# A wait behind each row scatter and output scatter on POOL, and one register for the scatters' bound

## The chip, the cores and the metric

The kernel runs on one core of one Trainium2 chip. The metric is the time of the program on the device in microseconds (us), the median of several runs. Engines are called as in the profile: PE is TensorE (PEld its weight loads), DVE VectorE, ACT ScalarE, POOL GpSimd, and SP the engine that issues plain transfers.

## The reference, cut to what matters

Eight sequences of 512 tokens of width 128 (4096 tokens) pass through a feed-forward layer with eight experts, a recurrent attention layer, and the same feed-forward layer again:

```python
x = x + 0.5 * ffn(layernorm(x))        # rms norm, nearest of 8 centroids picks the expert,
x = x + attn(layernorm(x))             #   y = (a * silu(g)) @ down_w[e], with a, g = x @ up_w[e]; plus its own input
x = x + 0.5 * ffn(layernorm(x))
```

Each token goes to one expert, so the tokens are sorted by expert before a feed-forward layer and put back in order behind it.

## The kernel before, in words

A tile is 128 tokens. 4096 tokens make 32 tiles; sorted by expert, with each expert's last tile filled up, they take 39 slots of 128 rows (SLOT_TILES). Each engine has its own instruction stream, written out by hand in one block per engine; the streams meet only at semaphores, which an engine raises behind an instruction and another (or the same) waits for.

The first feed-forward layer: POOL gathers the sorted tiles by indirect DMA (gather_x, L480), PE transposes, multiplies and transposes again, ACT and DVE copy and gate between PSUM and SBUF, and SP stores the results to a scratch in DRAM.

The attention layer goes over the eight batches in a pipeline. POOL gathers the first layer's results back (gather_y, L496), and for batch b forms the denominator (L512, L515) and the gated product (gated, L524 and L528), for which att_out on PE waits. As batches become ready, their normalised rows are scattered by expert into a scratch: scatter_rows(b) (L484 to L492) issues four indirect DMAs of 128 rows of 576 bytes each, without a wait between them. It first waits for the rows' positions (pos2, made by place on DVE, L898), for the rows (ACT, L739) and for two of their columns (DVE). In the loop of POOL (L542 to L554) scatter_rows(0), (1) and (2) stand between denominator and gated of the steps 7, 8 and 9; scatter_rows(3) to (7) follow behind the loop. The positions come in four groups of two batches, the last behind choose(1, 6, 8), ranks2(3) on PE and place(3).

The second feed-forward layer: SP loads the slots from the scratch (load_tile, L434) as the groups' scatters have landed (scattered[g]), with eight stores of empty rows (pad_tiles, L416) ahead of slot 17 (FIRST_LIST). PE runs, for each slot j, the up matmuls (L1312 to L1314), the down matmuls of slot j-4 (L1339), the transpose of slot j+2 (L1303) and the transposes of the hidden tile j-2 (L1328). ACT runs silu (L626), the copy of the transposed tile (L618), the copy of the hidden tile (L633) and the base rows (base_rows, L597). DVE runs the hidden product (L1012), the low part of the tile (L1003), and adds the result onto the base rows (L1020), which raises y_ready. Then scatter_out(j) on POOL (L500 to L506) sends the slot's 128 rows of 512 bytes to their tokens in the output; rows that belong to no token carry an index past the bound TOKENS - 1 and are dropped. There are 39 of these, behind all row scatters in POOL's stream. SP ends the program when all 39 have landed (out_stored, L443).

Of the kernel before, what the change touches and what calls it, by code (L numbers as in the profile page):

```python
# [34 lines left out]
P = 128  # L35
B, L, D = 8, 512, 128
E, HID = 8, 256
TOKENS = B * L
# [61 lines left out]
def macaron(nc, x_in, w_rkv, b_rkv, w_o, b_o, nu_log, gamma_log, ffn_scale, centroids, up_w, down_w, out):  # L100
# [12 lines left out]
    with ExitStack() as ctx:  # L113
        def sb(name, shape, dt=F32):
            return ctx.enter_context(nc.sbuf_tensor(name, shape, dt))
# [19 lines left out]
        in_tile = route_mem[:, slot_w:slot_w + tile_w].rearrange("p (s t) -> p s t", t=TILES)  # L135
        tok_id = route_mem[:, slot_w + tile_w:slot_w + 3 * tile_w].rearrange("p (s t) -> p s t", t=TILES)
        empty_row = sb("empty_row", [P, ROW_W])
        out_rows2 = rows_mem[:, :].rearrange("p (n d) -> p n d", d=D)
        out_rest = x_xn[:, SLOT_TILES * ROW_W:SLOT_TILES * ROW_W + 3 * D].rearrange("p (n d) -> p n d", d=D)
        up_raw = sb("up_raw", [P, E, 2 * HID])  # L140
# [101 lines left out]
        def out_buf(j):  # L242

            full = TILES * ROW_W // D
            return out_rows2[:, j, :] if j < full else out_rest[:, j - full, :]
# [115 lines left out]
        def xn_written(engine, f, b):  # L361

            if f == 0:
                engine.wait_ge(xn_act_ready, b + 1)
                engine.wait_ge(xn_pool_ready, b + 1)
            else:
                engine.wait_ge(xn_act_ready, B + b + 1)
# [78 lines left out]
        def _(pool):  # L446
            step = Counter(pool, const_made)
# [17 lines left out]
            step.mark(pool.iota(iota_j[:, :], [[0, 1]], base=0, channel_multiplier=1, **low))  # L465
            step.mark(pool.iota(offset[:, 0, :], [[REGION * P, E]], base=0, channel_multiplier=0, **low))
            step.after(step.mark(pool.memset(empty_row[:, :], 0.0)))
            pool.memset(empty_row[:, TOKEN:TOKEN + 1].bitcast(I32), TOKENS).then_inc(rows_filled, 1)
            for b in range(B):

# [8 lines left out]
            def gather_x(j):  # L479
                pool.indirect_dma_start(gathered[:, j % GATHER_BUFS, :], None, xn_dram,  # L480
                                        bass.IndirectOffsetOnAxis(ap=src_tok[:, j:j + 1], axis=0)
                                        ).then_inc(tile_gathered[j % GATHER_BUFS], 16)

            def scatter_rows(b):  # L484

                g = [b0 <= b < b1 for b0, b1 in GROUPS2].index(True)
                pool.wait_ge(pos2_ready, g + 1)
                xn_written(pool, 1, b)
                pool.wait_ge(ab_ready, 2 * (b + 1))
                for t in range(BT * b, BT * (b + 1)):  # L490
                    pool.indirect_dma_start(slot_dram, bass.IndirectOffsetOnAxis(ap=pos2[:, t:t + 1], axis=0),  # L491
                                            rows_out[:, t, :], None).then_inc(scattered[g], 16)  # L492

            def gather_y(t):

                pool.indirect_dma_start(xn[:, t, :], None, y_dram,  # L496
                                        bass.IndirectOffsetOnAxis(ap=pos_i[:, t:t + 1], axis=0)
                                        ).then_inc(y_gathered[t // BT], 16)

            def scatter_out(j):  # L500

                pool.wait_ge(y_ready, SLOT_TILES + j + 1)
                token = slot_rows2[:, j, TOKEN:TOKEN + 1].bitcast(I32)
                pool.indirect_dma_start(out_rows, bass.IndirectOffsetOnAxis(ap=token, axis=0),  # L504
                                        out_buf(j), None, bounds_check=TOKENS - 1,  # L505
                                        oob_is_err=False).then_inc(out_stored, 16)  # L506

            def denominator(b):

                pool.wait_ge(u_k_ready, b + 1)  # L510
                pool.wait_ge(ex_ready, b + 1)
                step.after(step.mark(pool.tensor_tensor(den[:, :], u_k[:, b % 2, :], gk[:, b % 2, :], ALU.add)))  # L512
                if b >= 2:
                    pool.wait_ge(inv_ready, b - 1)
                pool.tensor_tensor(den_r[:, b % 2, :], den[:, :], ex_r1[:, b % 2, :], ALU.mult).then_inc(den_ready, 1)  # L515
# [26 lines left out]
            for i in range(B + 2):  # L542
                if 2 <= i < B + 2:
                    denominator(i - 2)
                if i + Y_AHEAD < B:
                    for t in range(BT * (i + Y_AHEAD), BT * (i + Y_AHEAD + 1)):
                        gather_y(t)
                if i == 7:
                    pool.wait_ge(tokens_filled, 2)
                    scatter_rows(0)  # L550
                if i in (8, 9):
                    scatter_rows(i - 7)
                if 2 <= i < B + 2:
                    gated(i - 2)  # L554
            for b in range(3, B):
                scatter_rows(b)
            for j in range(SLOT_TILES):
                tile_here(pool, 1, j)
                scatter_out(j)
# [888 lines left out]
```

## Time and profile before

| | |
|---|---|
| median of 3 runs | 365.3 us (364.15 to 365.63) |
| the profiled execution | 366.13 us, span 364.4 us |
| granted TensorE clock, mean | 0.833 |
| busy, share of the span | PE 68%, PEld 52%, DVE 65%, ACT 51%, POOL 55% |
| the chain that ended last | PE 45%, DVE 28%, issue 11%, ACT 6%, POOL 4%, unknown queue 3%, DMA 2% |
| stages | first layer to about 120 us, attention to about 276 us, second layer to the end |

The span runs from the first to the last instruction of one profiled execution; the time of that execution is a little longer. Busy shares are averages over the three stages, each of which has its own limit. In a line of the timeline stand the start, the duration, the engine, the line of the code, the operation and what it writes and reads; in square brackets, the idle time of its engine just ahead of it and what ended that ("remote": something that the profile could not name; "issue": nothing that it shows). The span of an indirect DMA on POOL is that of its issue; its data moves later.

### The profile page before, as it was taken

How to read it: one execution, taken by the hardware profiler on the slowest of the kernel's cores; microseconds unless marked ns; L12 is line 12 of the kernel's file. 1: busy time of each engine (PE TensorE's matmuls, PEld its weight loads, DVE VectorE, ACT ScalarE, POOL GpSimd, SP SyncE). 2: the span in 40 equal slices, each digit the busy share in tenths (PEclk: the TensorE clock that was granted, in tenths of full speed). 3: DMA queues.
4: the chain of work that ended last, by engine and by line, in shares of the span. 5: the costliest groups of instructions: out<-in, count | busy, mean ns of one | idle time of the engine just before them, and what ended most of it. 6: DMA issues, size and time to landing. Idle time of an engine off the chain costs nothing.

```text
span 364.4 us, 5601 instructions
## 1 busy us (share of the span) xinstructions
PE 248.2 (68%) x1266; PEld 188.2 (52%) x1269; DVE 237.4 (65%) x755; ACT 185.0 (51%) x490; POOL 199.5 (55%) x211
## 2 busy tenths in 40 slices
PE   4990582999999255584595475673436887888982
PEld 3980442988888122143363253362323675777662
DVE  4868831455566263999999998999547253555451
ACT  2585133687886223436248267333226474676670
POOL 6430175465640375676785377688743554545556
PEclk9999997799999766666866866855558899989998
DMA  7892011233341221001101000001223344201100
GB/s 209 279 294 65 0 52 39 57 87 89 81 79 46 66 50 43 11 19 29 29 0 31 0 1 32 14 19 35 68 84 103 97 116 121 62 32 35 39 21 12
DMA packets 27880, 23.20 MB, mean 64 GB/s; under 512 B 4538, under 2 KB 24137, under 8 KB 27848
## 3 DMA queue, kind: packets, MB, share of 16 engines
q1 hardware_dynamic: 23304, 13.71, 13.2%
q0 software_dynamic: 4544, 9.12, 9.1%
q8 instruction: 13, 0.21, 0.2%
q14 instruction: 19, 0.16, 0.2%
HBM read 13.04 MB, written 10.23 MB: 64 GB/s over the span
## 4 chain that ended last, share of the span: by engine, by line
PE 45%; DVE 28%; issue 11%; ACT 6%; POOL 4%; another core or an unknown queue 3%; DMA 2%; ACTq 0%; POOLq 0%; DVEq 0%
PE y_ps L1339 9%; PE up_ps L1312 6%; PE ht_ps L1328 5%; PE up_ps L1314 5%; PE up_ps L1313 4%; DVE down_raw L1208 4%; PE tr L1303 3%; DVE rows_stats L772 3%; PE up_ps L1394 2%; PE tr L1243 2%; POOL x_xn L496 2%; PE y_ps L1257 2%; DVE rows_var L791 2%; PE up_ps L1257 2%
## 5 line engine op out<-in xcount | busy, mean ns | idle before, releaser
L1012 DVE TENSOR_TENSOR hid<-up_ps,silu 128x256 f32<-128x256 f32 x78 | 33.1, 425 | 52.4 <-ACT silu L626 31.5
L480 POOL DMA_INDIRECT gathered<-xn_scratch,src_tok x39 | 37.0, 948 | 47.0 <-DVE src_tok L994 22.9
L504 POOL DMA_INDIRECT out<-rows_mem,x_xn x36 | 35.4, 983 | 34.8 <-DVE rows_mem L1020 25.0
L1339 PEld LDWEIGHTS y_ps<-down_half,ht 128*128 128x128 f32 x312 | 46.4, 197 | 13.8 <-issue 8.8
L1339 PE MATMUL y_ps<-down_half,ht 128*128 x312 | 50.5, 285 | 2.8 <-issue 1.7
L1312 PE MATMUL up_ps<-up_hi,xt_hi 128*128 x78 | 39.4, 505 | 18.5 <-DVE xt_lo L1003 12.9
L496 POOL DMA_INDIRECT x_xn<-y_scratch,pos_i x32 | 32.8, 1025 | 25.7 <-DMA y_scratch<-y_out 16.8
L618 ACT ACTIVATE xt_hi<-tr,cols 128x128 fp32r<-128x128 f32 x78 | 28.7, 369 | 32.1 <-PE tr L1303 30.1
L1003 DVE SCALAR_TENSOR_TENSOR xt_lo<-tr,cols,xt_hi 128x128 fp32r<-128x128 f32 x78 | 27.0, 347 | 26.4 <-ACT xt_hi L618 22.9
L491 POOL DMA_INDIRECT slot_scratch<-rows_mem,pos x32 | 32.7, 1022 | 18.3 <-DVE pos L898 9.4
L626 ACT ACTIVATE silu<-up_ps 128x256 f32<-128x256 f32 x78 | 30.3, 388 | 18.9 <-PE up_ps L1314 10.7
L609 ACT ACTIVATE rows_log<-rows_arg 128x12 f32<-128x12 f32 x12 | 2.5, 212 | 67.6 <-DVE rows_arg L802 49.6
L633 ACT COPY ht<-ht_ps 128x256 f32<-128x256 f32 x78 | 29.2, 374 | 10.7 <-PE ht_ps L1328 8.1
L1314 PE MATMUL up_ps<-up_hi,xt_lo 128*128 x78 | 32.0, 410 | 0.0
L1313 PE MATMUL up_ps<-up_lo,xt_hi 128*128 x78 | 31.8, 407 | 0.0
L1328 PE MATMUL ht_ps<-ident,hid 128*128 128x128 f32 x156 | 31.0, 282 | 0.4 <-issue 0.4
L1384 PE MATMUL tr<-ident,xa 128*128 128x128 f32 x32 | 8.5, 416 | 33.3 <-ACT xa L723 28.3
L1312 PEld LDWEIGHTS up_ps<-up_hi,xt_hi 128*128 128x128 f32 x78 | 15.5, 199 | 24.1 <-issue 23.7
L1394 PE MATMUL up_ps<-xa_t,wrkv 128*128 128x512 f32 x32 | 25.0, 872 | 3.1 <-ACT xa_t L756 1.7
L1208 DVE RECIPROCAL down_raw<-den_r 128x512 f32<-128x512 f32 x8 | 26.8, 3344 | 0.0
L1243 PE MATMUL tr<-ident,x_xn 128*128 128x128 f32 x64 | 17.4, 428 | 11.3 <-DVE x_xn L1192 5.6
L1384 PEld LDWEIGHTS tr<-ident,xa 128*128 128x128 f32 x32 | 5.4, 207 | 36.3 <-ACT xa L723 30.0
(224 smaller groups left out, 613.5 us busy)
## 6 DMA issues: line engine op xcount, KB each, us to landing
x_xn<-slot_scratch SPq DMA_DIRECT2D x39, 72.0 KB, 1.9
y_scratch<-y_out SPq DMA_DIRECT2D x13, 192.0 KB
x_xn<-in_L_attn_inputs SPq DMA_DIRECT2D x8, 256.0 KB, 4.9
up_raw<-in_L_ffn_up_w SPq DMA_DIRECT2D x1, 2048.0 KB, 9.4
xn_scratch<-x_xn SPq DMA_DIRECT2D x8, 256.0 KB, 3.6
slot_scratch<-empty_row SPq DMA_DIRECT2D x9, 72.0 KB, 3.0
gathered<-xn_scratch,src_tok POOLq DMA_INDIRECT x39
out<-rows_mem,x_xn POOLq DMA_INDIRECT x36
```

The lines of the kernel that those rows point to most:

```text
L480: pool.indirect_dma_start(gathered[:, j % GATHER_BUFS, :], None, xn_dram, bass.IndirectOffsetOnAxis(ap=src_tok[:, j:j + 1], axis=0)).then_ ...
L491: pool.indirect_dma_start(slot_dram, bass.IndirectOffsetOnAxis(ap=pos2[:, t:t + 1], axis=0), rows_out[:, t, :], None).then_inc(scattered[g ...
L496: pool.indirect_dma_start(xn[:, t, :], None, y_dram, bass.IndirectOffsetOnAxis(ap=pos_i[:, t:t + 1], axis=0)).then_inc(y_gathered[t // BT] ...
L504: pool.indirect_dma_start(out_rows, bass.IndirectOffsetOnAxis(ap=token, axis=0), out_buf(j), None, bounds_check=TOKENS - 1, oob_is_err=Fal ...
L1012: v.tensor_tensor(hid[:, n % HID_BUFS, :], up_ps[n % 2][:, 0:HID], silu[:, n % 2, :], ALU.mult).then_inc(hid_ready, 1)
L1208: v.reciprocal(inv[:, s % 2, :], den_r[:, s % 2, :]).then_inc(inv_ready, 1)
L1312: mm(up_ps[n % 2][:, :], h, up_hi[:, at], start=True, stop=False)
L1313: mm(up_ps[n % 2][:, :], h, up_lo[:, at], start=False, stop=False)
L1314: mm(up_ps[n % 2][:, :], lo, up_hi[:, at], start=False, stop=True).then_inc(up_done, 1)
L1328: last = nc.tensor.transpose(ht_ps[n % 2][:, c * P:(c + 1) * P], hid[:, n % HID_BUFS, c * P:(c + 1) * P], ident[:, :])
L1339: last = mm(y_ps[n % 2][:, 0:D], ht[:, n % HT_BUFS, c * P:(c + 1) * P], down_half[:, at], start=c == 0, stop=c == 1)
L1394: mm(bank[:, :], wrkv[:, i * P:(i + 1) * P], xa_t[:, b % 2, :], start=True, stop=True).then_inc(rkv_done, 1)
```

## The change

Behind every row scatter and every output scatter, POOL writes 128x64 zeros into a new tile, pause_row, which nobody reads, and waits for its own semaphore before it goes on. The gathers get no such pause. The bound of the output scatters, TOKENS - 1, is put into one register early in POOL's stream, and each output scatter names that register.

```diff
         empty_row = sb("empty_row", [P, ROW_W])
+        pause_row = sb("pause_row", [P, P // 2])
...
             step.after(step.mark(pool.memset(empty_row[:, :], 0.0)))
+            last_token = pool.to_reg(TOKENS - 1)
...
+            def pause():
+
+                step.after(step.mark(pool.memset(pause_row[:, :], 0.0)))
+
             def scatter_rows(b):
...
                 for t in range(BT * b, BT * (b + 1)):
                     pool.indirect_dma_start(slot_dram, bass.IndirectOffsetOnAxis(ap=pos2[:, t:t + 1], axis=0),
                                             rows_out[:, t, :], None).then_inc(scattered[g], 16)
+                    pause()
...
                 pool.indirect_dma_start(out_rows, bass.IndirectOffsetOnAxis(ap=token, axis=0),
-                                        out_buf(j), None, bounds_check=TOKENS - 1,
+                                        out_buf(j), None, bounds_check=last_token,
                                         oob_is_err=False).then_inc(out_stored, 16)
+                pause()
```

## Rows read from the trace of the kernel before

**Rows 1.** Windows, one per feed-forward layer: length, busy time of each engine (instructions), clock, DMA.

```profile
62.00:120.50 58.50, 57.27 (x358) 49.63 (x358) 33.24 (x108) 44.89 (x136) 25.90 (x29) 0.94 0.30 72
277.50:359.00 81.50, 66.15 (x388) 54.17 (x388) 39.24 (x136) 49.68 (x154) 43.07 (x44) 0.96 0.22 66
```

**Rows 2.** The page: its first line, and the group of the output scatters.

```profile
span 364.4 us, 5601 instructions
...
L504 POOL DMA_INDIRECT out<-rows_mem,x_xn x36 | 35.4, 983 | 34.8 <-DVE rows_mem L1020 25.0
```

**Rows 3.** Timeline of the second layer, from 297 us.

```profile
297.57 0.28 DVE L1020 TENSOR_TENSOR rows_mem<-y_ps,rows_mem 128x128 f32<-128x128 f32 x1
...
298.71 0.98 POOL L504 DMA_INDIRECT out<-rows_mem,x_xn  x1 [2.55 <-DVE rows_mem L1020]
...
300.27 0.38 ACT L626 ACTIVATE silu<-up_ps 128x256 f32<-128x256 f32 x1
...
300.50 0.27 PE L1303 MATMUL tr<-ident,x_xn 128*128 128x128 f32 x1
...
301.28 0.98 POOL L504 DMA_INDIRECT out<-rows_mem,x_xn  x1 [0.30 <-issue]
...
303.08 0.37 ACT L618 ACTIVATE xt_hi<-tr,cols 128x128 fp32r<-128x128 f32 x1 [2.43 <-PE tr L1303]
```

**Rows 4.** Timeline around the last eight row scatters.

```profile
278.50 0.17 DVE L898 CAST pos<-pos 128x8 int32<-128x8 f32 x1
...
278.94 0.96 POOL L491 DMA_INDIRECT slot_scratch<-rows_mem,pos  x1 [9.42 <-DVE pos L898]
...
281.48 10.35 SPq L416 DMA_DIRECT2D slot_scratch<-empty_row  x8
...
290.42 0.38 ACT L626 ACTIVATE silu<-up_ps 128x256 f32<-128x256 f32 x1 [2.84 <-remote]
```

**Rows 5.** Timeline around the twelve row scatters ahead of those: first, last, a product, two waits.

```profile
254.60 1.01 POOL L491 DMA_INDIRECT slot_scratch<-rows_mem,pos  x1 [0.15 <-issue]
...
257.79 2.08 PE L1404 MATMUL ht_ps<-wo,down_raw 128*128 128x128 f32 x8
...
264.58 0.69 DVE L1192 TENSOR_TENSOR x_xn<-x_xn,ht_ps 128x512 f32<-128x512 f32 x1 [2.51 <-remote]
...
268.57 0.96 POOL L491 DMA_INDIRECT slot_scratch<-rows_mem,pos  x1 [0.30 <-issue]
270.29 0.17 DVE L791 SCALAR_TENSOR_TENSOR rows_var<-rows_var,rows_diff 128x8 f32<-128x8 f32 x1 [1.86 <-remote]
```

**Rows 6.** Timeline of POOL: two memsets, and multiplies behind its own signal or a scatter.

```profile
0.81 0.20 POOL L448 MEMSET ident<- 128x128 f32 x1 [0.29 <-POOLq L1438]
...
2.54 0.10 POOL L458 MEMSET within<- 128x8 f32 x1
...
148.11 1.92 POOL L512 TENSOR_TENSOR den<-up_raw 128x512 f32<-128x512 f32 x1 [5.38 <-ACT up_raw L714]
150.11 1.27 POOL L515 TENSOR_TENSOR den_r<-den,up_raw 128x512 f32<-128x512 f32 x1
...
241.07 2.01 POOL L528 TENSOR_TENSOR down_raw<-num,down_raw 128x512 f32<-128x512 f32 x1 [1.03 <-issue]
...
250.57 0.96 POOL L491 DMA_INDIRECT slot_scratch<-rows_mem,pos  x1 [0.30 <-issue]
251.56 1.27 POOL L524 TENSOR_TENSOR num<-num,u_kv 128x512 f32<-128x512 f32 x1
253.19 1.26 POOL L528 TENSOR_TENSOR down_raw<-num,down_raw 128x512 f32<-128x512 f32 x1 [0.36 <-POOL num L524]
```

**Rows 7.** Instructions of line 504: duration ns min/median/max, first and last start.

```profile
L504 POOLq MOVE  x39: 29/29/29, 291.8 to 358.7; - x39
```

**Rows 8.** Timeline of POOL: the first and the last of the last six scatters.

```profile
355.36 0.98 POOL L504 DMA_INDIRECT out<-rows_mem,x_xn  x1 [1.21 <-DVE rows_mem L1020]
...
361.80 0.98 POOL L504 DMA_INDIRECT out<-x_xn  x1 [0.30 <-issue]
```

## The prediction, made before any run of the changed kernel

> **What bounds the kernel now.** I read the page first, then the stages as windows, then the timeline of POOL beside the other engines in the last 110 us.
>
> The two feed-forward stages run the same 39 tiles. In the first, gathers on POOL feed the tiles; it takes 58.5 us and TensorE is busy for 57.3 of them. In the second, scatters drain them; it takes 81.5 us with 66.2 busy, at a like clock (0.94 and 0.96) [rows 1]. So some 23 us are lost in the second, and neither TensorE nor the clock explains it. POOL does not bound it by its busy time either: its 36 output scatters take 0.98 us each, and 25 us of idle time ahead of them are put down to waiting for VectorE [rows 2].
>
> The timeline of one period shows who is late [rows 3]. A tile transpose on TensorE starts at 300.50 and lasts 0.27; ScalarE, free since 300.65, needs nothing else for its copy of that tile, yet starts it at 303.08, 2.43 us late. In between POOL has issued three scatters, from 298.71 to 301.28, 0.30 apart. The same is to be seen behind the last eight row scatters: issued one behind the other from 278.94 on, with ScalarE held for 2.84 us until 290.42 [rows 4]. And in the run of twelve from 254.60 to 268.57 VectorE waits for signals that should long be there: 2.51 us until 264.58 for TensorE's output product, which ended at 259.87, and 1.86 us until 270.29 for a step of its own [rows 5]. When no scatter is near, such a step costs 0.08 us on POOL (148.11 + 1.92 = 150.03, next at 150.11) [rows 6].
>
> So I read: while POOL issues scatters back to back, signals between engines arrive late, and they arrive when a backlog of the scatters has drained. The drain has a rate: three scatters, 303.08 - 298.71 = 4.37 us, 1.46 each; eight, 290.42 - 278.94 = 11.48 us, 1.44 each. POOL issues them faster, every 1.27 us in the twelve ((268.57 - 254.60) / 11) and every 1.29 in the three. This is an inference from times that fit; the trace does not name the resource.
>
 From idle, an output scatter starts 0.86 us after VectorE's tile is done (297.57 + 0.28 to 298.71) [rows 3], a row scatter 0.27 us after VectorE's position (278.50 + 0.17 to 278.94) [rows 4]. Whether the MOVE makes this difference of 0.59 us, or the bound itself, the trace does not say: gain between 0 and 0.59 for each scatter from idle, zero taken, since below POOL is hardly ever idle.
>
> *The pause.* 71 memsets of 128x64 (32 row and 39 output scatters), each waited for by POOL. A memset of 128x8 takes 0.10 and one of 128x128 0.20 [rows 6], so I take 0.15. It starts at once behind a scatter: a multiply does so 0.03 later (250.57 + 0.96 to 251.56) [rows 6]. Then the next scatter must be released by the memset's signal: between 0.15 (254.60, behind a multiply with no wait [rows 5]) and 0.86; I take the 0.27 of rows 4, which is a scatter that waits for one signal, the nearest case. Period of a paused scatter: 0.98 + 0.03 + 0.15 + 0.27 = 1.43, floor 0.98 + 0.03 + 0.15 + 0.15 = 1.31, against 1.29 now. The 0.30 of idle time that now lies between scatters is replaced, so the pause is nearly free. And it closes a loop: if signals are late, so is the memset's, and POOL waits until the backlog is gone. The period then is the drain's, 1.44 to 1.46. Both readings meet; I take 1.45.
>
> *What waits behind it on POOL.* For batches 0 to 2 the four scatters stand ahead of the multiplies that gate attention, for which TensorE waits. Four periods cost 4 x (1.45 - 1.27) = 0.7 us more. For batch 1 that is covered: its multiply at 241.07 waited 1.03 us for POOL's own signal; for batch 2 only 0.36 is (253.19) [rows 6]. So the run of twelve starts about 0.4 later, at 255.0, and ends its issues at 255.0 + 12 x 1.45 = 272.4. The last eight need VectorE's position, now at 278.67. Of VectorE's two late waits in that stretch I count the larger as saved, 2.51, since the second may in part be work of others: 276.2, and the first of the eight starts 0.27 later at 276.4. They end at 276.4 + 8 x 1.45 = 288.0. Then 39 output scatters: the last starts at 288.0 + 38 x 1.45 = 343.1, ends at 344.1, and lands as long after as now (364.4 - 361.80 - 0.98 = 1.62 [rows 2, 8]): span 345.7.
>
> *Covers.* The tiles must be there in time. The second stage starts with its first matmul about 2.5 us earlier than now, at 275.0 instead of 277.5; at the first stage's 58.5 us it is done at 333.5, 9.6 us before POOL's last scatter. So POOL's queue becomes the bound, and up to 9.6 us of delay in tiles costs nothing. The queue of SP waits for the row scatters too: its eight pads, 10.35 us from 281.48 [rows 4], and then the loads of tiles 17 to 38. The twelve end 272.4 - 269.5 = 2.9 later than now, which may push pads and loads by as much; that lies within the 9.6.
>
> *Sum.* Span 345.7 against 364.4. The profiled execution took 366.13, the median of the runs is 365.3, 0.9 over the span: 345.7 + 0.9 = **346.6 us**.
>
> **The rivals.** *The cure is incomplete.* The pause's own signal is late each time by the 0.36 of 253.19 [rows 6]: period 1.79. The twelve end at 277.5 (from 256.0), and 46 more periods give 277.5 + 82.3 + 2.6 = 362.4, with 0.9 363.3 us. For it speaks that those multiplies also ran behind scatters; against it that four unpaused ones stood ahead.
>
> *No cure.* The late signals have another cause than POOL's spacing, or 1.31 to 1.43 is still too close to a drain of 1.44. Then only the cost is left: the last six scatters, back to back from 355.36 [rows 8], are 0.13 longer each but for the last: 365.3 + 0.65 = 366.0 us. For it speaks that ScalarE still had its silu's input in time at 300.27, with the second scatter of that burst already issued. The Trainium skill, "SBUF — State Buffer", section "Who interferes with whom", speaks for this rival: only the port pair that VectorE and POOL share causes contention, and TensorE and ScalarE wait on nobody. By that rule ScalarE's waits would not come from POOL's work in SBUF and the pause would buy nothing, 366.0; by the rows the waits end where a drain of scatters would, 346.6. I side with the rows, because the wait is for a signal and not for a port.
>
> *The release gets dear; slower.* The pause stops POOL's sequencer from preparing the next output scatter during the one before. If each is then released as from idle, 0.86 instead of 0.27, its period is 0.98 + 0.03 + 0.15 + 0.86 = 2.02: 288.0 + 38 x 2.02 + 2.6 = 367.4, with 0.9 **368.3 us**. It decides from a period of (364.4 - 2.6 - 288.0) / 38 = 1.94 on. For it speaks that every output scatter from idle shows about that 0.86; against it that the MOVE, which stands between the wait and the scatter, is gone.
>
> **How the numbers follow.** The forecast, signals on time and POOL's paused queue as the bound, gets 0.64. Its own range: 338.4 (floor period 1.31, and both late waits saved: 278.94 - 4.37 + 46 x 1.31 + 2.6 + 0.9) to 356.5 (1.61, nothing saved on the position: 278.94 + 46 x 1.61 + 2.6 + 0.9). Incomplete cure 0.12, no cure 0.12, dear release 0.12. A difference of 0.5%, 1.8 us, is about what a measurement of this kernel can tell from none. Faster: 0.64 and two thirds of the incomplete cure, 0.72. Same: 0.04 of that, 0.08 of no cure, 0.02 of the dear release, 0.14. Slower: 0.04 of no cure and 0.10 of the dear release, 0.14. Range 338.4 to 366.2: it holds the forecast, the incomplete cure and half of no cure, some 0.8.
>
> **What would show it.** Right: in the second stage ScalarE's waits for TensorE's transposes fall below 0.5 us each, tiles come every 1.5 us, POOL's scatters start 1.40 to 1.50 apart with a memset of 0.15 between them and no wait for VectorE, and the last tile is done well before the last scatter. VectorE's 2.51 and 1.86 go. Wrong: scatters 1.8 or more apart (the price is in the release or in the pause's own signal), or bursts of three with 2.4 us holes as before (the cause is not the spacing), or holes gone and the end unmoved (a later wait, SP's loads first).

## The result and the profile after

The changed kernel takes 357.65 us (median of 10 runs, 355.06 to 360.59), the kernel before beside it 365.66 us (10 runs): a ratio of 0.978, 95% interval [0.974, 0.982], 8.0 us faster. The forecast was 346.6 us, 18.7 us faster: the sign is right, the gain less than half. The profiled execution took 357.26 us, its span is 355.5. Single executions of a kernel differ by a per cent or so whatever the change: ratios are formed from the faster state alone, and of the traces below only those of e2 and e11 are from slower executions.

The two scatters, L491 and L504 before, are now L497 and L511, and lines from 509 on have moved down by 8; in the experiments they differ by up to four from these.

The groups of POOL's instructions in the changed kernel (busy us, mean ns, idle ahead and its releasers):

```profile
L511 POOL DMA_INDIRECT out<-rows_mem,x_xn x36 | 35.4, 983 | 23.5 <-issue 12.7 <-DVE rows_mem L1028 10.3 <-POOL pause_row L488 0.6
...
L497 POOL DMA_INDIRECT slot_scratch<-rows_mem,pos x32 | 32.9, 1027 | 11.7 <-issue 9.7 <-POOL pause_row L488 1.9
...
L488 POOL MEMSET pause_row<- 128x64 f32 x71 | 12.4, 175 | 0.0
```

The memset is 0.175 us, close to the 0.15 estimated. POOL still stands idle for 23.5 us ahead of output scatters, 34.8 before [rows 2].

The attention stage, as a timeline around the run of twelve row scatters and the last eight:

```profile
253.67 1.02 POOL L497 DMA_INDIRECT slot_scratch<-rows_mem,pos  x1 [0.16 <-issue]
...
254.69 0.17 POOL L488 MEMSET pause_row<- 128x64 f32 x1
...
255.14 0.96 POOL L497 DMA_INDIRECT slot_scratch<-rows_mem,pos  x1 [0.28 <-POOL pause_row L488]
...
256.35 2.08 PE L1412 MATMUL ht_ps<-wo,down_raw 128*128 128x128 f32 x8
...
259.24 0.69 DVE L1200 TENSOR_TENSOR x_xn<-x_xn,ht_ps 128x512 f32<-128x512 f32 x1
...
269.23 0.97 POOL L497 DMA_INDIRECT slot_scratch<-rows_mem,pos  x1 [0.28 <-issue]
...
273.04 0.17 DVE L906 CAST pos<-pos 128x8 int32<-128x8 f32 x1
...
273.98 0.96 POOL L497 DMA_INDIRECT slot_scratch<-rows_mem,pos  x1 [3.62 <-issue]
...
287.47 1.00 POOL L511 DMA_INDIRECT out<-rows_mem,x_xn  x1 [2.51 <-DVE rows_mem L1028]
```

Two neighbours are 1.41 us apart (255.14 to 256.55 and so on), and VectorE's sum with TensorE's product starts at 259.24, 0.81 us behind the end of the product at 258.43; before it started 4.71 us behind (264.58 and 259.87), after standing idle for 2.51 us [rows 5]. From the first row scatter of all (216.94, before 218.04) to the first of the last eight the changed kernel needs 57.0 us, before 60.9: 3.9 us won here. The position itself comes 4.4 us sooner on this count; the scatter starts 0.77 us behind it (273.04 + 0.17 to 273.98), before 0.27.

The second feed-forward layer, first as the two windows that answer to rows 1, then one hole of it, a stretch in which engines wait for signals and no tile moves on:

```profile
62.00:120.50 58.50, 56.00 (x355) 48.14 (x355) 33.37 (x110) 44.48 (x136) 25.13 (x28) 0.95 0.30 71
272.40:351.40 79.00, 66.32 (x388) 54.83 (x388) 39.13 (x135) 50.65 (x154) 51.52 (x90) 0.93 0.25 71
```

```profile
301.84 0.98 POOL L511 DMA_INDIRECT out<-rows_mem,x_xn  x1 [2.10 <-DVE rows_mem L1028]
...
302.80 0.18 POOL L488 MEMSET pause_row<- 128x64 f32 x1
...
303.26 0.98 POOL L511 DMA_INDIRECT out<-rows_mem,x_xn  x1 [0.28 <-issue]
...
303.70 0.27 PE L1311 MATMUL tr<-ident,x_xn 128*128 128x128 f32 x1
...
304.69 0.98 POOL L511 DMA_INDIRECT out<-rows_mem,x_xn  x1 [0.28 <-issue]
...
306.21 0.37 ACT L626 ACTIVATE xt_hi<-tr,cols 128x128 fp32r<-128x128 f32 x1 [2.37 <-PE tr L1311]
...
308.85 0.99 POOL L511 DMA_INDIRECT out<-rows_mem,x_xn  x1 [3.02 <-DVE rows_mem L1028]
```

This is the hole of rows 3 once more: ScalarE's copy comes 306.21 - 303.97 = 2.24 us behind the transpose's end, and 4.37 us behind the burst's first scatter, the same 4.37 as before, although the scatters are now 1.43 apart instead of 1.29. The memset behind 301.84 ends at 302.98, and its scatter starts 0.28 later, in the middle of the hole: POOL's own signal was not late. The stage still takes 79 us where the first layer takes 58.5.

So the gain of the profiled execution, 364.4 - 355.5 = 8.9 us, is 1.1 ahead of the first row scatter, 3.9 from there to the last eight, and 3.9 from there to the last output scatter (82.9 to 78.9).

### The profile page after: what moved, and what is told of

Read it like the earlier page. It is cut to its first block, busy times and chain, and to the rows that moved or that the text cites. A ratio compares the mean times of both kernels' runs of the same rounds, so it can differ in the third digit from the quotient of the medians.

```text
span 355.5 us, 5639 instructions
## 1 busy us (share of the span) xinstructions
PE 247.6 (70%) x1266; PEld 188.4 (53%) x1269; DVE 237.3 (67%) x755; ACT 185.2 (52%) x490; POOL 211.5 (59%) x282
## 4 chain that ended last, share of the span: by engine, by line
PE 45%; DVE 32%; issue 7%; ACT 5%; another core or an unknown queue 4%; POOL 3%; DMA 3%; ACTq 0%; POOLq 0%; DVEq 0%
PE y_ps L1347 10%; PE up_ps L1320 6%; PE up_ps L1322 6%; PE up_ps L1321 5%; PE ht_ps L1336 5%; DVE down_raw L1216 5%; DVE rows_stats L780 3%; PE tr L1311 3%; PE tr L1251 2%; POOL x_xn L503 2%; PE up_ps L1265 2%; PE up_ps L1402 2%; PE y_ps L1265 2%; DVE x_xn L1200 2%
## 5 line engine op out<-in xcount | busy, mean ns | idle before, releaser
L1320 PE MATMUL up_ps<-up_hi,xt_hi 128*128 x78 | 40.6, 520 | 13.1 <-DVE xt_lo L1011 10.1
L511 POOL DMA_INDIRECT out<-rows_mem,x_xn x36 | 35.4, 983 | 23.5 <-issue 12.7
L497 POOL DMA_INDIRECT slot_scratch<-rows_mem,pos x32 | 32.9, 1027 | 11.7 <-issue 9.7
L1402 PE MATMUL up_ps<-xa_t,wrkv 128*128 128x512 f32 x32 | 23.7, 833 | 3.6 <-ACT xa_t L764 2.2
```

Source lines behind the costliest of these rows:

```text
L1320: mm(up_ps[n % 2][:, :], h, up_hi[:, at], start=True, stop=False)
L1402: mm(bank[:, :], wrkv[:, i * P:(i + 1) * P], xa_t[:, b % 2, :], start=True, stop=True).then_inc(rkv_done, 1)
```

## The experiments

Theory A: signals between the other engines are late as long as POOL issues indirect transfers closer together than they drain; row scatters at 1.41 us were largely clear of that, output scatters at 1.43 were not. Its rivals: B, the output scatters' pause made the gain; C, the register did; D, holes do not hang on the spacing; F, what helps is that POOL stops at a wait; G, what counts is the scatter and not its rows; H, gathers hold nothing. All runs of one group were made on one chip and share their runs of the kernel before. The 128x256 pauses ran in two groups and had ratios of 0.984 and 0.972, so ratios are compared inside a group only.

**Group 1: which part.** e1 leaves out the pause behind output scatters, e2 the one behind row scatters, e3 both; e4 is the changed kernel with a longer pause.

```diff
# e1: scatter_out; e2: the same line in scatter_rows; e3: both
-                pause()
# e4
-        pause_row = sb("pause_row", [P, P // 2])
+        pause_row = sb("pause_row", [P, 2 * P])
```

> The pause stays behind the row scatters and goes from behind the output scatters. Theory A (signals come late while scatters follow each other faster than they drain; the 1.41 us spacing of the changed kernel cures the attention stage, but its 1.43 us is no longer than the drain in the second feed-forward stage, so the gain is the stage's earlier start): the last eight row scatters start near 274.0 and the second stage starts 5 us earlier than before, as in the changed kernel, and takes the 80.7 us of before: about 360 us, a third to a half of the gain lost at most. Rival B (the gain is made in the second stage by the output scatters' pause): near 365 us. Rival C (only the register held across the scatters matters): 357.6, no different from the changed kernel.

> The pause stays behind the output scatters alone. Theory A: VectorE waits 2.5 us and 1.9 us late in the run of twelve again, the last eight row scatters start near 278.9, the second stage takes 79 us from there: 362 to 364 us. Rival B: near 358 us. Rival C: 357.6 us.

> No pause anywhere; the bound of the output scatters is still held in one register. Theory A: the same as before, 365.3 us within 0.5%, row scatters 1.27 and output scatters 1.29 apart. Rival C: 357.6 us, all of the gain. A register that prices every scatter from idle 0.59 us less would give something between.

> Pauses of 128x256 instead of 128x64, both places: the memset should take 0.27 to 0.33 us (0.17 for 128x64 and 0.20 for 128x128), the period 1.52 to 1.58 us, longer than the drain of 1.44 to 1.46. Theory A, spacing against drain: signals come on time in the second stage too, ScalarE's waits of 1.9 to 2.4 us for TensorE's transposes fall under 0.5, POOL's queue bounds the stage: eight row scatters from about 275, then 39 output scatters at 1.55, the last from 275 + 46 x 1.55 = 346.3, the span 349, the time 351 us. Rival D (the holes of the second stage do not hang on the spacing): 39 tiles as now and a period 0.12 longer, 358 to 362 us with holes of 1.5 to 2.4 us as before.

Ratios to the kernel before: e1 0.987 [0.982, 0.992]; e2 0.999 [0.995, 1.003]; e3 0.999 [0.995, 1.004]; e4 0.984 [0.980, 0.989], median 350.34 us. B and C fall: neither the register nor the output scatters' pause of 128x64 buys anything alone, and the row scatters' pause does. Timelines of POOL, the last of the twelve row scatters and the first of the eight; first without pauses (e3), then with them (e1):

```profile
263.34 0.96 POOL L497 DMA_INDIRECT slot_scratch<-rows_mem,pos  x1 [0.30 <-issue]
273.30 0.95 POOL L497 DMA_INDIRECT slot_scratch<-rows_mem,pos  x1 [9.00 <-DVE pos L904]
```

```profile
266.38 0.96 POOL L497 DMA_INDIRECT slot_scratch<-rows_mem,pos  x1 [0.28 <-POOL pause_row L488]
...
270.11 0.96 POOL L497 DMA_INDIRECT slot_scratch<-rows_mem,pos  x1 [2.60 <-issue]
```

Counted from each kernel's first row scatter (213.00 and 214.34) the eight start after 60.3 us in e3 and after 55.8 in e1: 4.5 us, where the ratio says 4.7. From there to the last output scatter e3 takes 78.3, e2 78.7, e1 78.6, the changed kernel 78.9. So the second stage is the same with and without its pause of 128x64. In the profiled executions of the result it was 3.9 us shorter than before (82.9); that these are the pause's is not shown, and no run here settles where they come from, as the kernel before has no trace on this chip.

In its trace the longer pause does cure the second stage. Its window in e4, and a stretch of the timeline where POOL's scatters run:

```profile
266.50:339.90 73.40, 58.67 (x380) 51.60 (x380) 38.28 (x125) 49.58 (x152) 60.01 (x93) 0.92 0.26 78
```

```profile
299.78 0.27 PE L1311 MATMUL tr<-ident,x_xn 128*128 128x128 f32 x1
...
300.09 0.37 ACT L626 ACTIVATE xt_hi<-tr,cols 128x128 fp32r<-128x128 f32 x1 [0.17 <-PE tr L1311]
...
300.19 0.98 POOL L511 DMA_INDIRECT out<-rows_mem,x_xn  x1 [0.28 <-POOL pause_row L488]
...
301.15 0.34 POOL L488 MEMSET pause_row<- 128x256 f32 x1
...
301.24 0.27 PE L1311 MATMUL tr<-ident,x_xn 128*128 128x128 f32 x1
...
301.77 0.98 POOL L511 DMA_INDIRECT out<-rows_mem,x_xn  x1 [0.28 <-POOL pause_row L488]
...
329.39 0.29 DVE L1028 TENSOR_TENSOR x_xn<-y_ps,x_xn 128x128 f32<-128x128 f32 x1 [0.52 <-PE y_ps L1347]
...
341.40 0.98 POOL L511 DMA_INDIRECT out<-x_xn  x1 [0.28 <-POOL pause_row L488]
```

ScalarE's copy starts 0.04 us behind the transpose's end, tiles come 1.46 us apart, and output scatters 1.58 to 1.61 apart with one exception (2.20). VectorE has the last tile done at 329.68, 11.7 us ahead of the last scatter; in the changed kernel it is 1.6 us (351.34 and 352.92). So now POOL's queue is the bound. From the run of twelve on it never stands idle for a position, and from the first of the last eight (267.96) to the last output scatter (341.40) it takes 73.4 us, against 78.3 in e3 on the same chip. Counted in the timelines of the second stage, ScalarE has 12 waits of 1 us or more in the kernel before (22.4 us together), 9 in the changed one (16.8) and 2 in e4 (4.2). The fair neighbour of e4 is e3, which has 7 (13.0): without any pause the second stage differs as much as this from one trace to another. Rival D falls by the traces. By the times alone e4 and e1 are not told apart, as their intervals overlap; e4's trace is of its fastest execution (345.73 us), so its 4.2 us over e1 from the first row scatter to the last output scatter (130.2 and 134.4) are one trace against one.

**Group 2: the size of the pause.** Only the size of `pause_row` differs; e8 is the changed kernel itself.

> Pauses of 128x128: by 0.17 us for 128x64 and 0.34 for 128x256 the memset should take 0.22, the row scatters' period 1.46 and the output scatters' 1.48, just at the drain that was read from before (1.44 to 1.46 each). Theory A: the holes go in part or wholly; between the changed kernel and the 128x256 pauses or better than both, a ratio to before of 0.97 to 0.985; if the row scatters are clear, the last eight follow the run of twelve without a gap as with 128x256. Rival D (longer pauses help steadily, no threshold): about halfway between the changed kernel's gap of 4 us ahead of the last eight and none, 2 us.

> Pauses of 128x192: memset 0.28, periods 1.52 and 1.53 us, clear of the drain. Theory A: no hole over 0.5 us, POOL's queue is the bound from the run of twelve on, so 58 periods each 0.05 shorter than with 128x256: 3 us less than that kernel, a ratio to before near 0.975. Rival D: between its neighbours, no better than 128x256.

> Pauses of 128x512: memset 0.55, periods 1.79 and 1.80 us. Theory A: no holes, POOL's queue the bound, so the end is later than with 128x256 by 58 periods of 0.21: 12 us, a ratio to before of 1.015 to 1.02 (slower). Rival D (longer pauses help steadily): as good as 128x256 or better, 0.984 or less.

> The changed kernel itself beside the other sizes, on their chip. Both theories: a ratio to before of 0.974 to 0.982 as measured, the gap of 4 us ahead of the last eight row scatters, and holes in the second stage; theory A puts it behind the 128x192 pauses.

Ratios: e8 (128x64) 0.982 [0.975, 0.988]; e5 (128x128) 0.972 [0.963, 0.981]; e6 (128x192) 0.970 [0.962, 0.978]; e7 (128x512) 1.003 [0.999, 1.007]. The groups of e7, whose 71 memsets of 0.55 us make periods of 1.78 (rows) and 1.80 us (output):

```profile
L488 POOL MEMSET pause_row<- 128x512 f32 x71 | 38.9, 548 | 0.0
...
L511 POOL DMA_INDIRECT out<-rows_mem,x_xn x36 | 35.4, 983 | 10.6 <-POOL pause_row L488 8.7 <-DVE rows_mem L1028 1.7 <-DVE x_xn L1028 0.3
```

Past the cure each further bit of pause is paid in full. From the first of the last eight row scatters to the last output scatter e7 takes 83.2 us and e4 73.4: 9.8 us for 46 periods that are 0.21 us longer, 9.7. The expected 12 us over the 128x256 pauses can't be read from the times, as those ran in another group; over e6 e7 has 3.4% of the time of before, 12 us. In e7 tiles come 1.46 to 1.48 us apart nearly throughout, without a hole behind its first tiles. The sizes between are hardly told apart by the time (the intervals of all three overlap), but by the traces. The start of the twelfth row scatter to the next one is 4.46 us at a spacing of 1.41 (e8), 3.61 at 1.46 (e5), and 1.52 at 1.52 (e6), which is no gap. The output scatters want more: at 1.48 and at 1.53 holes remain, as this one in e6:

```profile
293.91 0.27 PE L1311 MATMUL tr<-ident,x_xn 128*128 128x128 f32 x1
...
295.16 0.37 ACT L626 ACTIVATE xt_hi<-tr,cols 128x128 fp32r<-128x128 f32 x1 [1.20 <-PE tr L1311]
...
296.92 0.98 POOL L511 DMA_INDIRECT out<-rows_mem,x_xn  x1 [1.94 <-DVE rows_mem L1028]
```

The 128x192 pauses were expected 3 us ahead of 128x256, with no hole left; ScalarE still has five waits of 1.1 to 2.0 us behind the first output scatter.

**Group 3: two sizes, no wait, half the rows.** e9 pauses rows by 128x64 and outputs by 128x224; e10 spaces by memsets for which POOL does not wait before the next scatter; e11 has no pauses and scatters half of each tile.

```diff
# e9
-                step.after(step.mark(pool.memset(pause_row[:, :], 0.0)))
+                step.after(step.mark(pool.memset(pause_row[:, 0:n], 0.0)))   # n = 64 or 224
# e10, rows of 3 * P
+                if len(paused) >= 2:
+                    step.after(paused[-2])
+                k = len(paused) % 2
+                paused.append(step.mark(pool.memset(pause_row[:, k * W:(k + 1) * W], 0.0)))
# e11, besides e3's edit
-                pool.indirect_dma_start(out_rows, bass.IndirectOffsetOnAxis(ap=token, axis=0),
-                                        out_buf(j), None, bounds_check=last_token,
+                pool.indirect_dma_start(out_rows, bass.IndirectOffsetOnAxis(ap=token[0:P // 2, :], axis=0),
+                                        out_buf(j)[0:P // 2, :], None, bounds_check=last_token,
```

> Row scatters with the 128x64 pause (period 1.41), output scatters with a pause of 128x224 (memset 0.31, period 1.56). Theory A, with the reading of the sizes so far that row scatters are nearly clear at 1.41 and output scatters only above 1.53: the last eight row scatters start 55.8 to 56.8 us behind the first one, the output scatters follow without a hole, so the last of them starts 56.8 + 8 x 1.41 + 38 x 1.56 = 127.4 us behind the first row scatter, against 130.2 with 128x256 in both places: 2 to 3 us less than that kernel. Rival D: output scatters at 1.56 still make holes of 1.5 us and more, and the time is that of the 128x192 pauses or worse.

> The pause without the wait for its own signal: memsets of 128x384 into two rows in turn, each waiting only for the memset two before it, so POOL goes from the memset straight to the next scatter; 0.98 + 0.44 + 0.15 gives a period of 1.57 us as with 128x256 and its wait. Theory A (the spacing alone): no gap ahead of the last eight, no hole in the second stage, the time within 0.7% of the 128x256 pauses. Rival F (what helps is that POOL's queue stands at a wait): gap of 9 to 10 us ahead of the last eight and holes of 2 us as before, a ratio to before of 1.0 or more.

> No pause, the bound in one register, and each output scatter writes only the first 64 rows of its tile (the other 64 rows of every tile are not written). Theory A, where the drain goes by rows: 64 rows drain in half of 1.45, 0.73 us, less than POOL's own spacing, so the holes of the second stage go: from the first of the last eight row scatters to the last output scatter 60 to 68 us in place of 78.3 with whole tiles and no pause; the attention stage, whose row scatters are whole, stays as it was (gap of 10 us ahead of the last eight). Rival G (each scatter costs the signals the same whatever it carries): 76 us or more, and holes as before.

> The 128x256 pauses with their wait, on the chip of the three kernels beside it, as their yardstick. A ratio to before of 0.980 to 0.989 as measured, no gap ahead of the last eight row scatters, output scatters 1.58 to 1.59 apart with one or two exceptions.

Ratios: e12 0.972 [0.965, 0.979], e10 0.968 [0.963, 0.974], e9 0.968 [0.963, 0.973], e11 0.999 [0.994, 1.003]. The groups of e10:

```profile
L515 POOL DMA_INDIRECT out<-rows_mem,x_xn x36 | 35.4, 984 | 5.9 <-issue 5.1 <-DVE rows_mem L1032 0.7 <-DVE x_xn L1032 0.2
...
L492 POOL MEMSET pause_row<- 128x384 f32 x71 | 31.6, 446 | 0.0
```

All its row scatters from the twelve on are 1.56 to 1.62 apart, without a gap ahead of the eight, and all its output scatters 1.57 to 1.60. It is as quick as the kernel that waits: the spacing cures, the wait does not, and F falls.

e9 does as well as both in time, but not as expected: its last output scatter comes 130.9 us behind the first row scatter, not 127.4. At 1.41 the last eight row scatters still hold ScalarE while tiles run beside them; here in e9, and in e12 at 1.57:

```profile
281.23 0.27 PE L1311 MATMUL tr<-ident,x_xn 128*128 128x128 f32 x1
...
283.36 0.37 ACT L626 ACTIVATE xt_hi<-tr,cols 128x128 fp32r<-128x128 f32 x1 [1.99 <-PE tr L1311]
```

```profile
282.39 0.27 PE L1311 MATMUL tr<-ident,x_xn 128*128 128x128 f32 x1
...
282.70 0.37 ACT L626 ACTIVATE xt_hi<-tr,cols 128x128 fp32r<-128x128 f32 x1 [0.17 <-PE tr L1311]
```

The copy comes 1.86 us behind its transpose in e9 and 0.04 in e12. So 1.41 was not clear for row scatters either; the attention stage had merely less to lose. (A longer wait of ScalarE ahead of that, 4.33 us for the third silu of the stage, does not belong here: with longer pauses it stays, 2.92 us in e12 and 4.02 in e7.) Output scatters at 1.56 are nearly clear: one wait of 1 us is left behind the first of them.

e11 goes to rival G: 79.9 us from the first of the eight to the last output scatter, 12 waits of 1 us or more (20.1 us). A hole of it:

```profile
328.41 0.91 POOL L510 DMA_INDIRECT out<-rows_mem,x_xn  x1 [0.64 <-issue]
...
329.62 0.91 POOL L510 DMA_INDIRECT out<-rows_mem,x_xn  x1 [0.30 <-issue]
...
330.29 0.27 PE L1309 MATMUL tr<-ident,x_xn 128*128 128x128 f32 x1
...
330.85 0.91 POOL L510 DMA_INDIRECT out<-rows_mem,x_xn  x1 [0.33 <-issue]
...
331.91 0.37 ACT L624 ACTIVATE xt_hi<-tr,cols 128x128 fp32r<-128x128 f32 x1 [1.49 <-PE tr L1309]
```

With half the rows a scatter takes POOL 0.91 us instead of 0.98, and the hold stays: behind two bursts of three (302.60 and 308.59) ScalarE's copy comes 4.26 and 4.18 us after the first scatter, 4.37 with whole tiles [rows 3]. It hardly goes by the rows.

**Group 4: gathers.** 16 gathers that fetch the first layer's result for attention go out 1.25 us apart from about 121 us on. e13 puts a pause of 128x64 behind each, e14 one of 128x224, both on top of e9; e15 is e9 again.

```diff
# gather_y, behind the gather; n = 64 or 224
+                pause(n)
```

> The two-size kernel, and a 128x64 pause behind each of the 32 gathers that fetch the first stage's result for attention: their spacing goes from 1.25 to 0.94 + 0.17 + 0.28 = 1.39 us. If gathers hold signals as scatters do (theory A, widened), VectorE's waits for its own steps of 0.5, 1.2 and 2.0 us between 136 and 143 shrink, and the first row scatter comes 1 to 3 us sooner behind the first gather than the 93.6 us of the two-size kernel. Rival H (only scatters hold signals): those waits stay and 16 gathers come 16 x 0.14 = 2.2 us later, so the first row scatter comes 0 to 2 us later.

> The same with a 128x224 pause behind each gather: spacing 0.94 + 0.32 + 0.28 = 1.54 us, clear of every hold seen. Theory A, widened: VectorE's waits for its own steps there fall under 0.2 us each; the first batch's four gathers end 3 x 0.29 = 0.9 us later, so the first row scatter comes between 3 us sooner and 1 us later than 93.6 us behind the first gather. Rival H: waits as they are, and 1 to 4.6 us later.

> The two-size kernel (128x64 behind row scatters, 128x224 behind output scatters, none behind gathers) on the chip of the two beside it: 93 to 94 us from the first gather for attention to the first row scatter, output scatters 1.56 apart, a ratio to before of 0.963 to 0.973 as measured.

Ratios: e15 0.973 [0.969, 0.978], e13 0.972 [0.968, 0.976], e14 0.980 [0.976, 0.985]. The same steps of VectorE in a timeline without the gathers' pause (e15) and with the short one (e13):

```profile
135.88 0.17 DVE L820 SCALAR_TENSOR_TENSOR rows_tmp<-rows_tmp,rows_arg 128x12 f32<-128x12 f32 x1 [0.20 <-DVE rows_tmp L816]
136.59 0.17 DVE L825 SCALAR_TENSOR_TENSOR rows_val<-rows_tmp,rows_val 128x12 f32<-128x12 f32 x1 [0.54 <-DVE rows_tmp L820]
...
139.43 0.88 DVE L780 BATCH_NORM_STATS2 rows_stats<-x_xn 128x6 f32<-128x128 f32 x4 [1.61 <-issue]
```

```profile
138.58 0.17 DVE L821 SCALAR_TENSOR_TENSOR rows_tmp<-rows_tmp,rows_arg 128x12 f32<-128x12 f32 x1
138.78 0.17 DVE L826 SCALAR_TENSOR_TENSOR rows_val<-rows_tmp,rows_val 128x12 f32<-128x12 f32 x1
...
141.27 0.87 DVE L781 BATCH_NORM_STATS2 rows_stats<-x_xn 128x6 f32<-128x128 f32 x4
```

VectorE's waits for its own steps go, as theory A in its widened form has it: gathers hold signals too, and H falls. But next to nothing is won, where e13 was expected 1 to 3 us sooner: with the pause VectorE waits for the gathers themselves (1.31 and 1.32 us in e13), and from the first gather to the first row scatter it is 92.8 us in e15, 92.5 in e13, 93.9 in e14.

## Why the prediction was right or wrong, point by point

- *The reading of the profile*, that signals come late while POOL issues scatters back to back and that this, not TensorE, slows the second layer's tiles, held: e4 and e10 change only POOL's spacing, and nearly all of ScalarE's late waits go; VectorE adds e4's 39 tiles within 54.6 us (275.1 to 329.7). Which resource holds the signals stays open. (The 2.43 us of rows 3 are ScalarE's idle time; behind the transpose's end its copy came 2.31.)
- *The price of the pause* held: 0.175 us for 0.15, a period of 1.41 (rows) and 1.43 us (output) against 1.43 estimated. (The lower end of its range sums to 338.3, not 338.4, which changes nothing.)
- *The register at nothing* held: e3 is at 0.999 [0.995, 1.004].
- **The step that failed is the one that put signals on time and POOL's paused queue as the bound at a period of 1.45 us.** Its term is 46 periods, 66.7 us from the first of the last eight row scatters to the last output scatter. It measured 78.9 us, 12.2 more, because the holes stayed: POOL stood idle for 23.5 us ahead of output scatters. Part of the miss was hidden, as the eight began at 273.98 and not at 276.4.
- *"It closes a loop"* is one reason. The prediction let the memset's own signal be late until the backlog is gone, so that POOL would fall into the drain's pace by itself. POOL's own signal is not late: 0.28 us behind the memset in the middle of a hole as elsewhere, and the period stayed at 1.43.
- *The drain*, read too short, is the other. Bursts gave 1.44 to 1.46; output scatters at 1.48 and 1.53 still make holes, and at 1.56 and 1.58 ScalarE has at most two waits of 1.0 to 1.1 us left behind the first of them. The forecast's 1.45 would have been too close as well: at 1.46 and 1.48 (e5) the stretch takes 76.3 us. With the cure POOL's queue does become the bound, at 1.58: 73.4 us in e4.
- *The rival "no cure"* held this case in its wording, that 1.31 to 1.43 is still too close to a drain of 1.44, and got 0.12. It was right for the output scatters, and wrong in that nothing would then be won: the row scatters' pause brings 1.3% alone (e1). By the rule of the Trainium skill, "SBUF — State Buffer", section "Who interferes with whom", that rival's 366.0 us would have come with ScalarE's waits unmoved; e4's trace has them at 4.2 us, in place of 13.0 in e3 on its chip and 22.4 in the kernel before, so they do come from POOL's transfers. They are waits for a signal and not for a port.
- *VectorE's position* was to come 2.5 us sooner and came 5.5 sooner (273.04, before 278.50 [rows 4]), 4.4 of it behind the first row scatter. That is as much as both late waits of rows 5 together, 2.51 + 1.86, where only the larger was counted. Of the 4.4 us the scatters kept 3.9, as the first of them started 0.77 us behind the position where 0.27 was summed.
- *The covers for batches 0 to 2* were misread. The 1.03 and 0.36 us of rows 6 were taken for POOL's own late signal, and the rival "incomplete cure" was priced with them. In the timeline of the kernel before they are waits for VectorE's reciprocals, which end at 240.93 and 253.05, 0.14 us ahead of those multiplies:

```profile
237.58 3.35 DVE L1208 RECIPROCAL down_raw<-den_r 128x512 f32<-128x512 f32 x1
...
249.71 3.34 DVE L1208 RECIPROCAL down_raw<-den_r 128x512 f32<-128x512 f32 x1
```

- *The dear release* did not come as priced. Released by the memset a scatter starts 0.28 us later each time; from idle the first output scatter still takes 287.47 - 286.65 = 0.82 us behind VectorE's tile, so the register's MOVE was not that cost. But the row scatter that stands idle for a position starts 0.77 or 0.78 us behind it in the changed kernel and in every other with a 128x64 or 128x128 pause behind rows (e1, e5, e8, e9, e13 to e15), and 0.27 or 0.28 in the kernels without (before, e2, e3, e11): half a microsecond whose cause is open.

## What to carry to other kernels

Where one engine issues indirect transfers back to back and others show waits for signals whose work has long ended, try a longer spacing: here 1.56 to 1.59 us for the output scatters instead of 1.29 took 1.6 to 3.2% off in three groups, the changed kernel's 1.43 some 2%, and 1.80 gave it all back. As groups differ, the one comparison inside a group is that of 128x192 (3.0%) with 128x64 (1.8%), whose intervals overlap. Find the spacing by trying sizes, since the bursts of the trace gave it 0.1 us too short. Before a wait is put down to an engine's own late signal, look for every other signal that its instruction waits for.

## What the runs showed of the hardware that was not expected

- The hold is nearly the same for scatters of 128 and of 64 rows (4.37 against 4.18 and 4.26 us, e11). The Trainium skill, "DMA: Bandwidth & Descriptors", section "Why a DMA increments its semaphore by 16 and not by 1", says that a transfer issued from GpSimd posts its count from all 16 engines whatever its shape; that would be such a cost per transfer, but no run here shows that it is the one.
- Gathers hold signals too, 1.25 us apart (e15), and at a spacing of 1.39 VectorE's waits for its own steps are gone there (e13).
- The engine that issues is not held by this itself: 0.26 to 0.29 us from its memset to its next transfer in the kernels that wait for the memset, wherever the transfer waits for nothing else.
